# One more filler step at each query-tile boundary, and weight loads issued together

## The diff under test

`finish_qt` takes three steps of the generator instead of two. At the start of the last stage, GpSimd issues the seven loads one after another without waiting for each to land; the two bias rows come last in the list instead of first; and TensorE, ScalarE and VectorE wait for all seven before the broadcasts of the rows, where before TensorE alone waited, for the rows, for wout and for the rest in turn.

```diff
@@ finish_qt
         if gen is not None:
             next(gen, None)
             next(gen, None)
+            next(gen, None)
         zbh = zb_sb[:]
         sc.wait("vector", st, h["pvz_done"][NKT - 1])
@@ p34
-    totals = []
     for dstw, srcw in (
-        (boutrow_sb[:], L["bout"][None, :]),
-        (bfforow_sb[:], L["bffo"][None, :]),
         (wout_sb[:].rearrange("p (kc m) -> p kc m", kc=8),
          L["wout"].rearrange("(kc p) m -> p kc m", p=128)),
...
         (wfo_sb[:], L["wfo"]),
+        (boutrow_sb[:], L["bout"][None, :]),
+        (bfforow_sb[:], L["bffo"][None, :]),
     ):
-        sc.wait("gpsimd", dwo, dwo.n)
         sc.g(lambda e, d=dstw, s=srcw, hh=dwo.h:
              e.dma_start(out=d, in_=s).then_inc(hh, 16))
         dwo.inc(16)
-        totals.append(dwo.n)
-    rows_t, wout_t, w_all = totals[1], totals[2], totals[-1]
-    L["p4_w_all"] = [w_all, False]
-    sc.wait("tensor", dwo, rows_t)
+    w_all = dwo.n
+    sc.wait("tensor", dwo, w_all)
+    sc.wait("scalar", dwo, w_all)
+    sc.wait("vector", dwo, w_all)
...
     sc.wait("tensor", sv, v_bcp)
-    sc.wait("tensor", dwo, wout_t)
@@ p4ab_stage
-            if not L["p4_w_all"][1]:
-                L["p4_w_all"][1] = True
-                sc.wait("tensor", dwo, L["p4_w_all"][0])
```

## The program it belongs to

```python
# x: (4, 4096, 1024) f32; C = 1024, 16 heads of 64
h    = layernorm(x) * gamma + beta
q,k,v = split(h @ w_qkv + b_qkv)
attn = softmax(q @ k.T / 8) @ v                 # per head, over all 4096 tokens
x2   = layernorm(x + (x + attn @ w_out + b_out))
s    = x2 @ Win + bin                           # 1024 -> 64
g    = einsum('btmh,mh->btm', relu(s[..., None] * W1 + b1), W2) + b2
out  = layernorm(x2 + (g @ Wout + bout))        # 64 -> 1024
```

## The kernel as it stood

| what | value |
|---|---|
| time, median of 2 runs | 2028.68 us (2027.84 to 2029.51) |
| time of the profiled execution | 2028.68 us |
| its span, slowest core (6) | 2027.1 us |
| spans of the 8 cores | 2015.6 to 2027.1 us |
| mean granted TensorE clock, by core | 0.884 to 0.889 |
| busy: TensorE / ScalarE / VectorE | 69% / 63% / 31% |
| exponentials (L845), 1024 of them | 1140.5 us busy, 251.6 us idle before them |
| ScalarE waits for VectorE before L719, 8 times | 105.5 us in total, longest 33.5 us |
| load of wout, 2048 KB, issue to landing | 17.1 us |
| load of xres, 512 KB, issue to landing (median) | 8.3 us |
| loads of win, rw1, w2b, wfo, 128 KB each | 3.2, 3.0, 4.5, 3.6 us |

### One profiled run, no edit

The page is one execution under the profiler, slowest core; times in us unless marked ns, Lnnn a source line. Parts: engine busy times, 40 slices in busy tenths (PEclk is TensorE's granted clock), DMA queues, the critical chain, the costliest instruction groups (busy, mean ns, idle before and its releaser), DMA issues. The chain is left out here.

```text
span 2027.1 us, 26532 instructions; the slowest of 8 cores (2015.6 to 2027.1 us)
## 1 busy us (share of the span) xinstructions
PE 1406.0 (69%) x8417; PEld 504.8 (25%) x8552; DVE 634.4 (31%) x870; ACT 1275.1 (63%) x1254; POOL 26.2 (1%) x35
## 2 busy tenths in 40 slices
PE   1543699688958976996789599869975764456343
PEld 0221233223313322332233133223321221212111
DVE  3664222313231222223122312231231111454664
ACT  1432488678858876887678588858876884112122
POOL 0000000000000000000000000000000000000000
PEclk9766799989989998999899999989998998677665
DMA  6331000100010010001000100100000001402202
GB/s 102 115 104 41 1 6 1 11 1 6 1 11 1 6 12 1 6 1 11 1 6 1 11 1 6 11 1 6 1 1 1 1 1 50 85 1 83 83 1 83
DMA packets 44596, 44.34 MB, mean 22 GB/s; under 512 B 34993, under 2 KB 35122, under 8 KB 44466
## 3 DMA queue, kind: packets, MB, share of 16 engines
q1 hardware_dynamic: 16162, 33.72, 5.8%
q0 software_dynamic: 28304, 8.92, 4.5%
HBM read 43.16 MB, written 8.39 MB: 25 GB/s over the span
## 5 line engine op out<-in xcount | busy, mean ns | idle before, releaser
L845 ACT ACTIVATE PT_sb<-score_ps,negB_sb 128x1024 bf16<-128x1024 f32 x1024 | 1140.5, 1114 | 251.6 <-PE score_ps L763 170.3
L761 PE MATMUL score_ps<-qT_sb,kT_sb 64*128 64x512 bf16 x1024 | 393.7, 392 | 211.7 <-ACT PT_sb L845 128.9
L777 PE MATMUL pv_ps<-PT_sb,v_sb 128*64 128x512 bf16 x1024 | 404.7, 395 | 42.1 <-DVE attnT_sb L803 27.5
L781 PE MATMUL pv_ps<-PT_sb,v_sb 128*64 128x512 bf16 x1024 | 406.0, 397 | 0.0
L763 PE MATMUL score_ps<-qT_sb,kT_sb 64*128 64x512 bf16 x1024 | 398.0, 396 | 0.0
L787 PE MATMUL z_ps<-PT_sb,onesb_sb 128*64 128x512 bf16 x1024 | 394.4, 385 | 0.0
L784 PE MATMUL z_ps<-PT_sb,onesb_sb 128*64 128x512 bf16 x1024 | 393.6, 384 | 0.0
L616 PE MATMUL qkv_ps<-xhq_sb,wq_sb 128*128 128x512 bf16 x1022 | 283.6, 393 | 23.5 <-issue 11.1
L761 PEld LDWEIGHTS score_ps<-qT_sb,kT_sb 64*128 64x128 bf16 x1024 | 92.5, 93 | 583.7 <-issue 582.0
L777 PEld LDWEIGHTS pv_ps<-PT_sb,v_sb 128*64 128x64 bf16 x1024 | 111.7, 109 | 224.8 <-issue 174.0
L800 DVE RECIPROCAL zb_sb<-z_ps 128x512 f32<-128x512 f32 x32 | 107.4, 3358 | 153.9 <-PE z_ps L787 113.5
(11 more groups left out here) (81 smaller groups left out, 807.7 us busy)
## 6 DMA issues: line engine op xcount, KB each, us to landing
xtile_sb<-x SPq DMA_DIRECT2D x32, 512.0 KB, 3.9
xres_sb<-x SPq DMA_DIRECT2D x16, 512.0 KB, 8.3
out<-u_sb SPq DMA_DIRECT2D x16, 512.0 KB, 3.6
wq_sb<-wqkv POOLq DMA_DIRECT2D x24, 256.0 KB, 5.9
wout_sb<-wout POOLq DMA_DIRECT2D x1, 2048.0 KB, 17.1
win_sb<-win POOLq DMA_DIRECT2D x1, 128.0 KB, 3.2
rw_sb<-rw POOLq DMA_DIRECT2D x1, 128.0 KB, 3.0
w2b_sb<-w2b POOLq DMA_DIRECT2D x1, 128.0 KB, 4.5
```

What stands on the lines that cost most here:

```text
L761: e.matmul(o, w, r, start=True, stop=True))
L777: a=s0, b=s1: e.matmul(o, w, r, start=a, stop=b, skip_group_check=True))
L781: e.matmul(o, w, r, start=a, stop=b, skip_group_check=True))
L845: e.activation(out=o, in_=i_, func=AF.Exp, bias=b, scale=0.125))
```

## Measured

The edit hardly moved the run time (-0.36%).

| | before | with the change |
|---|---|---|
| time, median | 2030.65 us (42 runs) | 2023.53 us (43 runs) |
| ratio of the times | | 0.9964, 95% interval 0.9949 to 0.9978 |
| span of the profiled execution | 2027.1 us | 2023.0 us (cores 2009.5 to 2023.0) |
| start of the first to end of the last exponential, median of the cores | 1472.5 us | 1455.8 us |
| last exponential to first matmul of the output projection | 32.2 us | 43.3 us |

The change makes the kernel 0.4% faster, about 7 us; forecast were about 25. The table splits the result: attention gained 16.7 us, the handover to the last stage lost 11.1 us, and the last stage itself is the same.

A forecast was written before the change was run, and what follows sets the result against it. Attention was taken as paced by ScalarE's exponentials, costliest between subgroups. Per subgroup 10.2 less 1.3, 2.0 and 2.6 leaves 4.3 us, times 7 is 30; 2028.7 - 30 + 5 = 2004 us, 8 in 10 between 1988 and 2018.

The forecast's parts named there:

- 30 us gained in attention: Attention stage: a net gain of 4.3 us at each of 7 subgroup boundaries, together 30 us.
- 5 us lost with the loads: Start of the last stage: broadcasts follow the loads, so the projection starts at 1739.5 instead of 1734.67, 5 us later.
- the price of the third step at the inner boundaries: Three inner boundaries of a subgroup: the third step lengthens gaps where ScalarE already waits for scores, together 2.6 us.
- the price of the last steps in the last query tile: Key-tile slots: two bound steps move in, each making ScalarE wait 0.98 us, together 2.0 us per subgroup.
- the landing of the loads: Last stage: wout takes its 17.1 us from 1706.81, the others and the rows land some 5 us later, at 1729.
- what the boundary holds: Between subgroups: two bound steps and the negB chain leave the gap, 2.2 us stay, 10.2 us gained at each of 7.
- strongest counter-case: Inner boundaries: waits for the move out of qkv_ps, 3 us at 21; loads 8 us; 2052 us, no separate chance.
- the chain among the exponentials: Within each subgroup: the negB chain now runs among the exponentials and costs 1.3 us.

## Looking back

### Why the prediction was wrong

The prediction had 2004 us: 30 us gained in attention, 5 us lost with the loads. Measured were 2023.5 us: 16.7 us gained in attention and 11.1 us lost at the handover to the last stage. The direction was right, and so was the list of what gains and what costs, but both terms of the sum were mis-sized, by 13.3 and 6.1 us. The steps that failed are the price of the third step at the inner boundaries, the price of the last steps in the last query tile, and the landing of the loads; and the granted clock of TensorE, which moved in three places, was put at nothing.

**The main cause of the measured outcome.** A generator step is a piece of the next subgroup's work: the projections' steps, twelve bound steps with a matmul and a reduction on VectorE, and the chain of small instructions that gives negB, without which the next subgroup's first exponential can't start. A subgroup has four query tiles and so three inner boundaries, and a distance runs from the start of one exponential to the start of the next. The third step takes 12.4 us out of each subgroup where it meets the next, but 10.0 us of that come back inside the subgroup, and the loads take most of what is left. At that meeting, the distance from the last exponential to the next subgroup's first falls from 13.36 to 2.95 us, and the first five distances after it from 8.01 to 6.04. Inside, the three inner boundaries grow by 4.6 us and the rest of the subgroup by 5.4 us. Over 7 subgroups 2.4 us each are left, 16.7 us; forecast were 4.3 us each. With the third step alone and the old loads the kernel took 2010.7 us, ratio 0.9927; with the loads as well 2023.5 us, 0.9964.

**Right: what the boundary holds.** The prediction said that with the third step all 73 steps are spent before the last query tile ends, that the last two bound steps and the chain leave the gap between subgroups, and that 10.2 us go there. It was 10.4 us. Its parts were shown: with one more step in the last `finish_qt` alone, so that only the chain passes ahead of the reciprocal, the distance was 9.22 us (4.1 us less, the reciprocal of 3.36 and the product of 0.69 us), and the kernel took 1990.8 us. The other 6.3 us are the two bound steps and the chain themselves.

**Wrong: the third step at the inner boundaries, 2.6 us for the three.** It was 4.6 us (0.7, 3.2 and 0.8). The prediction gave one price for the step, wherever it stood. What makes the dear one is which kind of step stands behind the reciprocal in VectorE's queue: 4 matmuls, 4 more, or the move to SBUF. At the second inner boundary it is now the move of a v tile, whose transposes wait for it; the reciprocal and the product hold the move up until 1423.41 us of the trace, it starts at 1423.52, and TensorE sits 3.95 us. With 3, 4, 2 and 0 steps in the four `finish_qt` calls of a subgroup, the same 73 in total and the same 9 at inner boundaries, that move comes ahead of the reciprocal: the second boundary costs 13.06 us instead of 14.8, the third 10.55 instead of 11.3, and the kernel took 1989.0 us (ratio 0.9816), 1.1% less than with 3, 3, 3. Loads were those of before in both. Part of the 3.2 us is the clock: with the whole change TensorE had the same wait of 3.95 us in all 48 subgroups looked at (the second to the seventh on 8 cores), and the lower clock began in it or within 1.1 us of its end; in the 20 where it lasted less than 4 us the boundary took 14.34 us, in the 28 where it lasted longer 15.40 us. What is left after that was not split between the wait and the clock. The prediction had a wait for the move as its strongest counter-case, with 3 us at each of 21 boundaries; it came true at 7 of them.

**Wrong: two bound steps in key-tile slots, 2.0 us.** It was three slots in which ScalarE waits, not two. Before, the tenth bound step stood in the last slot of the subgroup, and its wait ended in the gap, where it cost nothing of its own; now it has a slot in the middle. Three times 0.98 us are 2.9 us, and the chain among the exponentials costs 1.31 us (the distance before the last exponential went from 1.31 to 2.62 us), as priced at 1.3. That makes 4.25 of the 5.12 us by which the rest of the last query tile grew, from 39.04 to 44.16 us. The other 0.9 us are the clock: in 24 of the 48 subgroups that rest ran wholly at full clock and took 43.20 us, 4.16 more than before; in the other 24 a part of it ran at the lower clock and it took 45.13 us.

**Missed on the other side: the start of a subgroup, 2.0 us.** Before, TensorE came out of the gap at half clock, and the fourth and fifth distances were 2.03 and 2.36 us instead of 1.21. With the change they are 1.21. That this is the clock and not the shorter gap is shown by the run with one more step in the last `finish_qt` alone, where the gap stayed at some 9 us: 30 of its 48 subgroups started with less than 2 us at the lower clock, and their first five distances took 6.03 us; 11 started with over 7 us of it and took 8.01 us, as before.

Per subgroup the account closes: of the 4.3 us forecast, the gap gave 0.2 more and the start 2.0 more, while the inner boundaries cost 2.0 more, the rest of the last query tile 1.8 more and the rest of the others 0.3, which leaves 2.4 us.

**Wrong: the loads, 5 us.** It was right that the broadcasts of the two bias rows, 10.4 us on TensorE and VectorE, no longer hide behind the load of wout. The size failed in the landing: the prediction let all loads land 22 us after the first issue, wout's old 17.1 us and 5 more. They landed after 26.85 us, since wout itself took 23.0 us. So the stretch from the first issue to the projection is 26.85 + 10.6 = 37.4 us where it was 27.9. That makes 9.6 us on the slowest cores. As medians of the cores it went from 24.9 to 36.4 us: the core from which the prediction read its 27.9 us was one of the two latest. With the rows issued first and waited for by themselves, TensorE alone waiting for the others, and all else of the change kept, the loads landed after 26.7 us just the same, the stretch from the last exponential to the projection fell from 43.3 to 33.0 us, against 32.2 before, and the kernel took 2009.7 us. The cost is the order of the rows together with the single wait (the run changed both; but the rows, issued last, landed 22.5 us after their issue and so after wout, which leaves a wait of their own nothing to gain without the new order), not that the loads are issued together. Issuing them together gained nothing either: wout's landing ended the wait before, 24.9 us after the first issue as a median, and the full set has landed after 25.7 us.

The wait for all seven follows from their single count. The Trainium skill, on the page "DMA: Bandwidth & Descriptors", section "Why a DMA increments its semaphore by 16 and not by 1", says that with two transfers in flight on one semaphore a count can be reached before the earlier one has fully landed. No run here tests that; the rows had their own semaphore in the experiment for that reason.

### What to carry to other kernels

When a generator fills gaps of a pipeline, count at which of its steps each gap falls, before and after, down to the kind of step: a step whose result TensorE needs at once must not be queued on VectorE behind the long instruction that ends a tile. Moving one short chain ahead of a long instruction at the end of a stage (one step more, in the last call alone) gained 1.6% here, the whole change with one step more everywhere and its loads 0.4%. A gap can cost more than its length: what the clock takes at the start of the next stretch, 2.0 us here, goes with it. When loads are issued together, those on which a chain of work hangs go first and are counted by themselves; a wait for the whole list puts all of that chain behind the slowest.

### What the runs showed of the hardware

The granted clock of TensorE fell where the engine had sat idle, and the price shows in the waits of ScalarE. Stretches at the boundary into the last subgroup, first of the kernel before, then after (stretch, its length, busy us and count of each engine, granted clock, DMA share, GB/s):

```profile
core 6: us, PE busy (x) PEld busy (x) DVE busy (x) ACT busy (x) POOL busy (x), PEclk, DMA share, GB/s
1510.00:1532.00 22.00, 11.58 (x79) 4.38 (x77) 7.71 (x15) 10.64 (x10) 0.00 (x0) 1.00 0.00 0
1532.00:1546.00 14.00, 5.88 (x26) 1.63 (x26) 3.83 (x5) 7.56 (x10) 0.00 (x0) 0.52 0.00 1
1546.00:1560.00 14.00, 10.17 (x74) 3.43 (x72) 0.00 (x0) 12.91 (x12) 0.00 (x0) 0.99 0.00 0
```

```profile
1510.00:1521.00 11.00, 8.60 (x45) 2.59 (x45) 2.35 (x8) 5.41 (x9) 0.00 (x0) 0.69 0.00 1
1521.00:1535.00 14.00, 8.33 (x58) 2.99 (x60) 3.60 (x2) 12.98 (x12) 0.00 (x0) 1.00 0.00 1
```

Before, TensorE sat 6.92 us between two score matmuls, and from 1532 to 1546 us, in that gap and after it, the granted clock was 0.52 of full speed, its lower level of 1.2 GHz; then it was at 2.4 GHz again. The row of the matmul that ended the gap, from the timeline of TensorE before:

```profile
1538.99 0.58 PE L761 MATMUL score_ps<-qT_sb,kT_sb 64*128 64x512 bf16 x1 [6.92 <-ACT PT_sb L845]
```

After, the subgroup starts at full clock; the 0.69 ahead of it is a stretch at the lower level around the end of the last query tile. From the first to the last exponential the lower level took 106 us before (median of the cores), 74 us with the change, 59 us with one more step in the last call alone, and 22 us with 3, 4, 2 and 0 steps.

The second inner boundary shows the same from the other side. With a wait of 3.95 us of TensorE for the transposes, a part of it was at the lower level in all 48 subgroups of the run with the whole change; with a wait of 1.25 us, before and with 3, 4, 2 and 0 steps, in none of 48.

No experiment set the clock, but three places let its price be read at the same program and about the same gap, since some subgroups met the lower level and some did not, or not for as long: 8.01 against 6.03 us in the first five distances of a subgroup (one more step in the last call alone), 45.13 against 43.20 us in the rest of the last query tile, and 15.40 against 14.34 us at the second inner boundary (both with the whole change).

The Trainium skill, on the page "TensorE: Matmul & The Clock Gate", section "Part 1: The HAM clock gate (the "warmup" mystery)", says that the array runs at 1.2 GHz by default and that activity releases it to 2.4 GHz; the traces agree, with 0.52 where TensorE had sat 6.92 us, and 1.00 after the shorter gap of the changed kernel.

Also not expected: seven loads of 2.6 MB issued within about 5 us had all landed within 28 us of the first issue on every core, in either order, as late as wout alone did when it was issued third and waited for two small loads first. A bias row of 4 KB took 22.5 us when it was issued behind wout and 6.4 us when it was issued first.
